# Turning the quantised h of a decoder layer with two transposing DMAs, and the down projection at the end of the step

### What does this kernel compute?

```python
def fp4_quant_dequant(x):              # blocks of 16 along the last dim
    xb = x.reshape(shape[:-1] + (shape[-1] // BLOCK, BLOCK))
    scale = jnp.maximum(jnp.max(jnp.abs(xb), axis=-1, keepdims=True) / 6.0, 1e-12)
    idx = jnp.searchsorted(_MID, jnp.abs(xb / scale))
    return (_GRID[idx] * jnp.sign(xb) * scale).reshape(shape)

def fp4_linear(x, w):
    return jnp.einsum('bsk,nk->bsn', fp4_quant_dequant(x), fp4_quant_dequant(w))

x = _layernorm(x + self_attention(x))
x = _layernorm(x + cross_attention(x, ctx_1024))
gate, up = fp4_linear(x, w_gate), fp4_linear(x, w_up)      # 256 -> 704
h = jax.nn.silu(gate) * up
x = _layernorm(x + fp4_linear(h, w_down))                  # 704 -> 256
```

### Which lines change?

SyncE issues two transposing DMAs in each step, SBUF to SBUF, one for each part of h, from `hq16` to `hqt16`. They take the place of TensorE's 12 transposes and ScalarE's two copies. The three groups of down-projection matmuls, which stood around the scores, all stand at the end of TensorE's step. SyncE's order is new too: the attention load first, then the store of the previous step's output tile, the two transposes, and the load of x; the store of the last tile stands behind the loop.

```diff
             for r in range(STEPS):
-                nxt = r + 2
-                if nxt < TILES:
-                    sp.wait_ge(s["xb_o"], r + 1)
-                    sp.dma_start(x_o[:, nxt % 2, :], x[nxt])...
-                    sp.wait_ge(s["cn_ps_o"], r + 1)
-                    sp.dma_start(att[:, nxt % 2, :], att_tiles[nxt])...
-                dn = tile_of(r, DOWN)
-                if dn is not None:
-                    sp.wait_ge(s["y"], dn + 1)
-                    sp.dma_start(out[dn], y_sb[:, dn % 2, :])...
+            def store(tile):
+                sp.wait_ge(s["y"], tile + 1)
+                sp.dma_start(out[tile], y_sb[:, tile % 2, :])...
+            def turn_h(part, done, tile):
+                for half in range(2):
+                    sp.wait_ge(s[done + str(half)], tile + 1)
+                at_least(sp, "down_c", tile)
+                sp.dma_start_transpose(hqt16[:, part, :].rearrange("p (c n) -> p c n", n=P), hq16[:, part, :])\
+                  .then_inc(s["ht" + str(part)], 16)
             for r in range(STEPS):
+                nxt, dn, gone = r + 2, tile_of(r, DOWN), tile_of(r - 1, DOWN)
+                if nxt < TILES:
+                    sp.wait_ge(s["cn_ps_o"], r + 1)
+                    sp.dma_start(att[:, nxt % 2, :], att_tiles[nxt])...
+                if gone is not None:
+                    store(gone)
+                if dn is not None:
+                    turn_h(0, "hh", dn)
+                    turn_h(1, "hq", dn)
+                if nxt < TILES:
+                    sp.wait_ge(s["xb_o"], r + 1)
+                    sp.dma_start(x_o[:, nxt % 2, :], x[nxt])...
+            store(TILES - 1)

 TensorE, each step:
                 def down(n):
                     h_part, w_part = PARTS[n]
-                    pe.wait_ge(s["ht" + str(h_part)], dn + 1)
+                    pe.wait_ge(s["ht" + str(h_part)], 16 * (dn + 1))
                     for c in range(IC):
...
                     first_scores(0)
-                if dn is not None:
-                    pe.wait_ge(s["hq0"], dn + 1)
-                    pe.wait_ge(s["hq1"], dn + 1)
-                    at_least(pe, "stat_f", dn)
-                    turn_split(bank[0], hq16, 0, IC).then_inc(s["ht_ps0"], 1)
-                    at_least(pe, "mt_b", before(r, SCORES))
-                    at_least(pe, "stat_o", before(r + 1, NORM1))
-                    turn_split(bank[1], hq16, 1, IC).then_inc(s["ht_ps1"], 1)
                 if sc is not None:
                     first_scores(1)
...
-                if dn is not None:
-                    down(0)
-                    down(1)
                 if sc is not None:
...
-                    at_least(pe, "ht1", before(r + 1, DOWN))
                     turn(bank[1], flat(a.mx[:, :, :]), 1).then_inc(s["mt_ps_b"], 1)
-                if dn is not None:
-                    down(2).then_inc(s["down_c"], 1)
                 if sc is not None:
                     pe.wait_ge(s["mt_b"], sc + 1)
                     shifted(a, 0).then_inc(s["score_b0"], 1)
                     products(a.q[:, 0], k_b[:, sc], 1, False)
                     shifted(a, 1).then_inc(s["score_b1"], 1)
+                if dn is not None:
+                    at_least(pe, "stat_f", dn)
+                    down(0)
+                    down(1)
+                    down(2).then_inc(s["down_c"], 1)

 ScalarE, each step:
-                if dn is not None:
-                    for part in range(2):
-                        act.wait_ge(s["ht_ps" + str(part)], dn + 1)
-                        at_least(act, "down_c", dn)
-                        act.activation(hqt16[:, part, :], bank[part].bitcast(F16)[:, 0:IP], ACT.Copy)\
-                           .then_inc(s["ht" + str(part)], 1)
```

More of the change, by code:

```diff
@@ L70 @@
     "x2_norm xq_c xq_high xq_split xt_ps_c xt_c gate0 up0 gate1 up1 tanh0 tanh1 h0 h1 rnd0 rnd1 hf0 hf1 hh0 hh1 hq0 hq1 "
-    "ht_ps0 ht_ps1 ht0 ht1 down_c stat_f rstd_f y y_out0 y_out1 "
+    "ht0 ht1 down_c stat_f rstd_f y y_out0 y_out1 "
     "dve_step pool_step"
@@ L255, in _ @@
                 sp.dma_start(att[:, o, :], att_tiles[o]).then_inc(s["att_in" + str(o)], 16)
-            for r in range(STEPS):
-                nxt = r + 2
+            def store(tile):
+                sp.wait_ge(s["y"], tile + 1)
+                sp.dma_start(out[tile], y_sb[:, tile % 2, :]).then_inc(s["y_out" + str(tile % 2)], 16)
+            def turn_h(part, done, tile):
[4 more added lines that the diff above has]
+                  .then_inc(s["ht" + str(part)], 16)
+            for r in range(STEPS):
+                nxt, dn, gone = r + 2, tile_of(r, DOWN), tile_of(r - 1, DOWN)
+                if nxt < TILES:
+                    sp.wait_ge(s["cn_ps_o"], r + 1)
+                    sp.dma_start(att[:, nxt % 2, :], att_tiles[nxt]).then_inc(s["att_in" + str(nxt % 2)], 16)
+                if gone is not None:
[3 more added lines that the diff above has]
+                    turn_h(1, "hq", dn)
                 if nxt < TILES:
@@ L260, in _ @@
                     sp.dma_start(x_o[:, nxt % 2, :], x[nxt]).then_inc(s["x_in" + str(nxt % 2)], 16)
-                    sp.wait_ge(s["cn_ps_o"], r + 1)
-                    sp.dma_start(att[:, nxt % 2, :], att_tiles[nxt]).then_inc(s["att_in" + str(nxt % 2)], 16)
-                dn = tile_of(r, DOWN)
-                if dn is not None:
-                    sp.wait_ge(s["y"], dn + 1)
-                    sp.dma_start(out[dn], y_sb[:, dn % 2, :]).then_inc(s["y_out" + str(dn % 2)], 16)
+            store(TILES - 1)
             for n in ("y_out0", "y_out1"):
@@ L693, in high_of_h @@
                     act.wait_ge(s["hf" + str(half)], tile + 1)
-                    at_least(act, "ht_ps0", tile)
+                    at_least(act, "ht0", 16 * tile)
                     act.activation(hq16[:, 0, half * HALF:(half + 1) * HALF], hq[:, half, :], ACT.Copy)\
@@ L842, in low_of_h @@
                     pool.wait_ge(s["hh" + str(half)], tile + 1)
-                    at_least(pool, "ht_ps1", tile)
+                    at_least(pool, "ht1", 16 * tile)
                     pool.tensor_tensor(hq16[:, 1, to], hq[:, half, :], hq16[:, 0, to], ALU.subtract)\
@@ L1151, in low_of_h @@
                     dve.wait_ge(s["hh" + str(half)], tile + 1)
-                    at_least(dve, "ht_ps1", tile)
+                    at_least(dve, "ht1", 16 * tile)
                     dve.tensor_tensor(hq16[:, 1, to], hq[:, half, :], hq16[:, 0, to], ALU.subtract)\
```

### What did one profiled run look like?

The page is one execution under the profiler, slowest core; times in us unless marked ns, Lnnn a source line. Parts: engine busy times, 40 slices in busy tenths (PEclk is TensorE's granted clock), DMA queues, the critical chain, the costliest instruction groups (busy, mean ns, idle before and its releaser), DMA issues.

```text
span 528.2 us, 17749 instructions; the slowest of 8 cores (518.9 to 528.2 us)
## 1 busy us (share of the span) xinstructions
PE 432.5 (82%) x6052; PEld 326.3 (62%) x6052; DVE 419.5 (79%) x1025; ACT 311.9 (59%) x579; POOL 215.2 (41%) x351
## 2 busy tenths in 40 slices
PE   2788888888878978888888879879889887987875
PEld 2667667676757866665666556566566565655543
DVE  3778778888644234689999999999999999999793
ACT  2597898889968655445554644555555465454231
POOL 2231231312111343325546645645655664563341
PEclk9798999999989979799999999999999999988989
DMA  7920111100351210000001001101101100000000
GB/s 207 306 82 11 13 23 13 23 12 13 45 148 12 52 31 22 22 2 22 3 31 33 12 21 33 32 2 31 32 2 32 32 12 3 12 12 1 12 11 22
DMA packets 42328, 19.04 MB, mean 36 GB/s; under 512 B 34048, under 2 KB 40192, under 8 KB 42112
## 3 DMA queue, kind: packets, MB, share of 16 engines
q1 hardware_dynamic: 42240, 17.90, 13.6%
HBM read 13.70 MB, written 4.19 MB: 34 GB/s over the span
## 4 chain that ended last, share of the span: by engine, by line
issue 26%; DVE 24%; PE 20%; ACT 17%; POOL 8%; DMA 2%; DVEq 1%; ACTq 1%; POOLq 0%; SPq 0%
ACT scores L599 5%; DVE mx L943 5%; ACT e L574 5%; PE work L280 4%; PE scores L294 4%; PE work L340 2%; DMA small_sb<-small 2%; POOL hq L837 2%; DVE q L920 2%; POOL tg L835 2%; POOL xq L874 2%; ACT q L564 2%; PE work L294 2%; DVE hh L1087 1%; POOL rstd_f L814 1%
## 5 line engine op out<-in xcount | busy, mean ns | idle before, releaser
L943 DVE TENSOR_REDUCE mx<-scores 128x8 f32<-128x1024 f32 x64 | 77.3, 1211 | 19.5 <-PE scores L307 19.5
L574 ACT ACTIVATE e<-scores 128x1024 f32<-128x1024 f32 x64 | 64.8, 1021 | 5.0 <-PE scores L324 5.0
L294 PE MATMUL scores<-wgu,xqt 128*128 128x352 f16 x384 | 65.2, 322 | 1.6 <-ACT xqt L724 1.6
L294 PEld LDWEIGHTS scores<-wgu,xqt 128*128 128x128 f16 x384 | 38.3, 100 | 22.6 <-issue 2.5
L746 ACT ACTIVATE hqt<-work 128x768 f16<-128x768 f16 x32 | 24.2, 808 | 32.3 <-PE work L346 32.3
L463 PE MATMUL work<-wdn,hqt 128*128 128x256 f16 x288 | 36.8, 276 | 7.8 <-ACT hqt L746 7.8
L805 POOL TENSOR_TENSOR wnorm<-wnorm,wmagic 128x384 f32<-128x384 f32 x12 | 12.0, 998 | 74.6 <-DVE wnorm L1012 74.6
L324 PE MATMUL scores<-mt,negsel 128*128 128x128 bf16 x512 | 40.7, 224 | 1.7 <-ACT mt L581 1.7
L334 PE MATMUL work<-e,v 128*32 128x128 f32 x1024 | 39.6, 281 | 1.6 <-ACT e L574 0.7
L581 ACT ACTIVATE mt<-work 128x128 bf16<-128x128 f32 x32 | 8.9, 277 | 51.6 <-PE work L340 51.6
L324 PEld LDWEIGHTS scores<-mt,negsel 128*128 128x128 bf16 x512 | 29.9, 99 | 9.6 <-issue 4.7
(11 more groups left out here) (154 smaller groups left out, 1123.0 us busy)
## 6 DMA issues: line engine op xcount, KB each, us to landing
wraw<-w_ffn SPq DMA_DIRECT2D x3, 768.0 KB, 15.3
xt_a<-xt SPq DMA_DIRECT2D x4, 512.0 KB, 15.9
x_o<-x SPq DMA_DIRECT2D x16, 128.0 KB, 2.2
ctx_dram<-ctx SPq DMA_DIRECT2D x16, 128.0 KB, 3.0
wraw<-ctxt SPq DMA_DIRECT2D x4, 512.0 KB, 8.9
att<-ctx_dram SPq DMA_DIRECT2D x16, 128.0 KB, 2.2
out<-y_sb SPq DMA_DIRECT2D x16, 128.0 KB, 1.7
wself<-w_self SPq DMA_DIRECT2D x2, 512.0 KB, 8.6
```

Source lines behind the costliest of these rows:

```text
L294: ins = pe.matmul(to[:, 0:width], lhs[:, x_part, c, :], w(w_part, c), start=(c == 0 and n == 0), stop=(c == KC - 1 and n == len(PARTS) - 1))
L574: act.activation(t.e[:, 2 * pair:2 * pair + 2, :, :].rearrange("p g h n -> p (g h n)"), scores[:, 2 * pair:2 * pair + 2, :].rearrange("p g ...
L943: dve.tensor_reduce(t.mx[:, 2 * pair:2 * pair + 2, 0:PER_BANK], scores[:, 2 * pair:2 * pair + 2, :].rearrange("p g (h k) -> p g h k", k=P) ...
```

### What were the times without the change?

| | before |
|---|---|
| median of 3 runs (lowest to highest) | 529.25 us (528.22 to 538.66) |
| span of the profiled execution (its time is the lowest of the three) | 528.2 us, slowest core; the cores 518.9 to 528.2 |
| busy, share of the span | PE 82%, DVE 79%, PE weight loads 62%, ACT 59%, POOL 41% |
| hardware DMA queue | 17.90 MB, 13.6% of the 16 engines' span |
| chain that ended last | issue 26%, DVE 24%, PE 20%, ACT 17%, POOL 8%, DMA 2% |

### Faster or slower?

Change in run time: +4.8%.

The changed kernel takes 553.37 us (median of 4 runs, 552.29 to 555.53) where the kernel before takes 528.74 us beside it. The ratio is 1.0484 with a 95% interval of 1.0454 to 1.0514: slower by 24.6 us. The ratios here leave out executions in a slower state that the chip shows at times, such as the one of 538.66 us of the kernel before, so they differ a little from the quotients of the medians. The profiled execution spans 550.8 us on its slowest core (542.7 to 550.8), against 528.2 us.

The account below looks back on a forecast made before the run. The prediction took DVE to bound the pipelined phase. It summed 529.25 us + 0 in the steps + 3 at the end, with half a us of delay over the steps, to 533 us, range 526 to 556.

Parts of the forecast that it names:

- What goes, goes from engines with slack, so no gain from it: Each of 16 steps: removing 12 TensorE transposes and two ScalarE copies, together 1.51 us, brings no gain.
- + 0 in the steps: Pipelined steps: the sum adds 0 to 529.25 us there, as DVE bounds them and the change takes nothing from it.
- half a us of delay over all of them: Pipelined steps: small delay added to the sum, half a us in total over the steps.
- The down projection takes 2.1 us at the end, and the next step's work slips by nearly 2 us into 1.56 us of slack.: Step's end: down projection runs about 387.5 to 389.6; TensorE's 1.56 us idle ahead of xq's turn takes most of the push.
- the step of the sum: Step boundary: nearly 2 us push of TensorE's next work, mostly taken up by 1.56 us idle; + 0 in the steps.
- DVE would notice little.: Next step: TensorE's idle time takes up most of the nearly 2 us push, so little of it reaches DVE.
- A transposing DMA takes about 3 us, two in line 4 to 5, and there are 7 us of room.: Each step: two 192 KB DMAs fit between h ready at 380.54 and the scores' end at 387.55.
- The slow way that was priced, at 590 us: Strongest way to slower: 6 us DMAs leave some 4 us per step in 15 steps; slower by over 2% had 0.32.
- At the end 3 us are lost, since SyncE stores tile 14 before it turns tile 15.: Last tile: DMAs issue only after 520.86, matmuls begin about 3 us later; before, they began at 521.07: +3 us.

### Why was the prediction wrong?

The main cause of the measured 24.6 us is TensorE's clock. The change took TensorE's work out of the stretch between the first scores and the split products, and the idle 1.6 us there let the clock fall to half in the 8 us of work behind it. With 12 matmuls that nobody needs put into that stretch, and nothing else changed (the filled kernel), it takes 536.9 us instead of 553.4. That 553.4 us lies inside the stated range of 526 to 556 is luck: the upper part of that range was opened for slow DMAs, and they weren't slow.

- **"What goes, goes from engines with slack, so no gain from it"; "+ 0 in the steps", with half a us of delay over all of them.** This step failed: 13 steps took 263.97 us where they had taken 243.87, 20.1 us more. There was indeed no gain, but the prediction gave TensorE's work no worth where it stood, and there it had been keeping the clock up. The granted clock behind that stretch was 1.00 before, and after the change 0.57, then 0.50, then 0.69, until 8 us later. The work from the split products to the end of the down projection is busy for 8.1 us, against 5.4 us at full clock in the filled kernel.
- **"The down projection takes 2.1 us at the end, and the next step's work slips by nearly 2 us into 1.56 us of slack."** The size of the first term was wrong: 2.94 us at the lower clock, begun late as well. At full clock the step of the sum was right: with the stretch filled the matmuls take 2.13 us in most steps, and such steps last 18.8 to 19.2 us, as before the change.
- **"DVE would notice little."** It was said for a small delay and failed with the larger one. Over 11 steps, DVE's own instructions got longer. The lines of the changed kernel, then those of the kernel before (busy us, mean ns, idle before):

```profile
L1062 DVE TENSOR_TENSOR tg<-hh,hs 128x352 f32<-128x352 f32 x22 | 22.0, 999 | 0.0
L1066 DVE TENSOR_SCALAR hm<-tg 128x352 uint32<-128x352 uint32 x22 | 13.4, 608 | 1.2
L1071 DVE TENSOR_SCALAR hm<-hm 128x352 f32<-128x352 f32 x22 | 13.3, 606 | 1.2
```

```profile
L1061 DVE TENSOR_TENSOR tg<-hh,hs 128x352 f32<-128x352 f32 x22 | 15.9, 721 | 0.0
L1065 DVE TENSOR_SCALAR hm<-tg 128x352 uint32<-128x352 uint32 x22 | 11.8, 534 | 1.2
...
L1070 DVE TENSOR_SCALAR hm<-hm 128x352 f32<-128x352 f32 x22 | 7.4, 338 | 1.2
```

  These three together are 13.6 us longer over the 11 steps. By the starts of the write of ctx, 11 steps grew from 207.59 us to 225.62, by 1.64 us each; in them DVE is busy for 12.3 us more in all, as durations overlap and some small instructions got shorter, and idle for 5.8 us more, of which waits for the down projection's sum and for the last norm's scale make 5.2 us. So two thirds of what a step lost are longer instructions of DVE and not waits. The path can be followed in one step of the changed kernel. TensorE, busy with the down projection, turns x1 (the output of the first norm) late, at 400.55; ScalarE, which works in the order written for it and copies the turned x1 first, gets to xq (the quantised input of gate and up) 1.8 us behind DVE's end of it instead of at once; GpSimd, behind that, starts its part of h at 402.76 and 404.18 and runs beside the DVE instructions at 403.29 and 404.28, which take 0.89 and 0.88 us where the shortest of their kind take 0.33. Of the last line's two instructions in a step, one takes 0.88 us in each of the 12 steps from 260 to 490 us after the change, and the other 0.33 to 0.34; before it, all of them took 0.33 to 0.34. That the overlap is what lengthens them was read from the times, not tested by itself. The Trainium skill, "SBUF — State Buffer", under "Who interferes with whom", says that VectorE and GpSimd share one pair of ports, which an instruction that takes it holds to its end while the other is blocked, and it counts tensor_scalar among those of VectorE that can take it; the trace agrees, with 0.88 us for 0.33 us when GpSimd runs beside it. In the kernel that moved the down projection without any transposing DMA the last of the three lines has the same mean, 607 ns, so it isn't the DMA traffic that lengthens them; in the filled kernel it is 385 ns.
- **"A transposing DMA takes about 3 us, two in line 4 to 5, and there are 7 us of room."** Right for one, 2.8 us from issue to landing, and right that there is room: they are over more than 6 us before the step's end needs them. The two in line were quicker than estimated, 2.58 us of the queue together. The slow way that was priced, at 590 us with DMAs of 6 us, isn't what happened (and its own terms, matmuls that end near 395 where TensorE's next work began at 387.97, less 1.56 us of slack, give some 5 us a step and not 4): with no transposing DMA at all the moved down projection alone makes 550.4 us.
- **"At the end 3 us are lost, since SyncE stores tile 14 before it turns tile 15."** Right in mechanism and short in size: 5.2 us, of which 3.3 us is the later start (the matmuls begin 3.90 us behind the start of the output of tile 14 instead of 0.62) and 1.9 us again the clock, as they take 4.00 us at a granted clock of 0.50, behind 4.34 us of idle time, instead of 2.13. With the filled stretch and the last tile turned ahead of the store, the end takes 4.91 us, where it took 10.45 in the changed kernel and 5.29 before, and the kernel 531.8 us, ratio to before 1.0047.

### What carries over to other kernels?

Before work is moved away from TensorE, or to another place in a loop, look at what the stretch that it leaves then holds: read the granted clock by windows in each stretch, and price what comes behind at half clock too. An engine with slack can still be needed busy; here 1.5 us of useless matmuls a step brought back some 16 of 24.6 us. The work need not be saved for this to happen: with the down projection moved to the step's end and no transposing DMA, the kernel took 550.4 us, ratio to before 1.0358. And a DMA whose latency is covered in the loop stands bare in the last round, where the order of the queue that issues it counts.

### What did the runs show of the hardware?

- Idle time alone does not settle what the clock does. The kernel before leaves TensorE idle for 1.56 us ahead of the turn of xq, behind 2.8 us in which it was busy for 2.72, and there the clock stays at 1.00; after the change an idle time of 1.59 us, behind a window of 1.5 us in which TensorE was busy for 0.80, is followed by 0.57 and 0.50. In the filled kernel the clock still falls in some steps that look alike in the order of their work. The Trainium skill, "TensorE: Matmul & The Clock Gate", under "What's actually happening", has two levels, 1.2 and 2.4 GHz, with a gate that follows how busy the engine has been; the trace agrees on the two levels, with windows at 1.00 and 0.50, and on the second point from 245 to 488 us, where the mean is 0.83 in the changed kernel and 0.96 with the stretch filled.
- Two transposing DMAs of 192 KB, float16, SBUF to SBUF, occupy SyncE's queue for 2.58 us together. Between 389.20 and 390.70 us, with them under way beside the first scores, 131 GB/s were moved and the clock was still at 1.00.
